# Expert gate and up products in three f32r passes instead of one f32 product, with two shared chunks moved in among the experts

**Trace summary.** The page is one execution under the profiler, slowest core; times in us unless marked ns, Lnnn a source line. Parts: engine busy times, 40 slices in busy tenths (PEclk is TensorE's granted clock), DMA queues, the critical chain, the costliest instruction groups (busy, mean ns, idle before and its releaser), DMA issues.

```text
span 201.7 us, 3025 instructions
## 1 busy us (share of the span) xinstructions
PE 186.1 (92%) x928; PEld 145.0 (72%) x928; DVE 114.4 (57%) x294; ACT 78.1 (39%) x182; POOL 130.3 (65%) x152
## 2 busy tenths in 40 slices
PE   4998899999889989899999999999999997999990
PEld 4975667668577968677777776777777776888860
DVE  0649998996999995543353332233332332238895
ACT  2611690066246856124544333444344433711110
POOL 4899997999979940677787777777777334100000
PEclk9999999999999999999999999999999999999998
DMA  4759999997000798333899999999632111399602
GB/s 134 286 155 344 408 326 357 386 379 222 7 0 0 240 287 285 90 111 108 242 285 306 314 319 301 303 303 301 211 102 93 64 45 51 70 360 347 209 0 104
DMA packets 22511, 42.64 MB, mean 211 GB/s; under 512 B 3142, under 2 KB 15915, under 8 KB 22496
## 3 DMA queue, kind: packets, MB, share of 16 engines
q1 hardware_dynamic: 18848, 34.10, 51.2%
q0 software_dynamic: 3072, 8.08, 12.8%
q10 hardware_dynamic: 576, 0.27, 0.5%
HBM read 32.24 MB, written 10.51 MB: 212 GB/s over the span
## 4 chain that ended last, share of the span: by engine, by line
PE 52%; DVE 23%; POOL 10%; DMA 7%; issue 5%; ACT 2%; DVEq 0%; POOLq 0%; ACTq 0%
PE banks L1111 14%; PE banks L1132 11%; PE banks L1032 8%; DMA y_scratch<-toep,row_to 7%; PE banks L1045 6%; PE banks L913 4%; DVE oT L651 3%; POOL kv L277 3%; DVE x_sb L889 3%; PE banks L1099 3%; DVE prod L643 3%; PE banks L1123 3%; POOL prod L331 2%; PE banks L941 2%; DVE prod L641 2%
## 5 line engine op out<-in xcount | busy, mean ns | idle before, releaser
L372 POOL DMA_INDIRECT y_scratch<-toep,row_to x32 | 33.4, 1044 | 16.8 <-issue 8.9
L367 POOL DMA_INDIRECT toep<-z_scratch,row_of x32 | 31.3, 980 | 17.1 <-DVE row_of L735 7.6
L795 DVE TENSOR_TENSOR act_u<-act_g,banks 128x176 f32<-128x176 f32 x32 | 10.8, 338 | 41.4 <-ACT act_g L516 41.4
L941 PE MATMUL banks<-kv,toep 128*128 128x384 f32 x64 | 26.5, 496 | 2.3 <-DVE prod L643 2.3
L1111 PE MATMUL banks<-wgu,xeT 128*128 128x352 f32 x80 | 27.0, 460 | 0.0
L277 POOL TENSOR_TENSOR kv<-ctxT 128x512 f32<-128x512 f32 x24 | 24.2, 1040 | 3.0 <-DMA ctxT<-in_ctx 3.0
L1045 PE MATMUL banks<-sdn,sa 128*128 128x256 f32 (+1 forms) x96 | 23.1, 384 | 0.7 <-DVE sa L780 0.7
L522 ACT ACTIVATE toep<-banks 128x256 f32<-128x256 f32 x32 | 12.3, 383 | 27.3 <-DMA y_scratch<-toep,row_to 14.5
L1132 PE MATMUL banks<-wdn,toep 88*128 88x256 f32 x80 | 20.9, 383 | 1.0 <-DVE toep L801 1.0
L801 DVE COPY toep<-banks 88x256 f32<-88x256 f32 x32 | 13.4, 420 | 14.2 <-PE banks L1123 14.2
L1045 PEld LDWEIGHTS banks<-sdn,sa 128*128 128x128 f32 (+1 forms) x96 | 17.7, 189 | 4.0 <-DVE sa L780 1.2
(11 more groups left out here) (134 smaller groups left out, 337.1 us busy)
## 6 DMA issues: line engine op xcount, KB each, us to landing
wgu<-in_w_gate_up SPq DMA_DIRECT2D x10, 704.0 KB
kv<-in_w_gate_up SPq DMA_DIRECT2D x6, 704.0 KB
y_scratch<-xnT SPq DMA_DIRECT2D x1, 4096.0 KB, 23.8
kv<-y_scratch SPq DMA_DIRECT2D x8, 512.0 KB, 7.4
wdn<-in_L_ffn_w_down SPq DMA_DIRECT2D x10, 352.0 KB
kv<-in_L_ffn_w_down SPq DMA_DIRECT2D x6, 352.0 KB
toep<-t_scratch SPq DMA_DIRECT2D x3, 512.0 KB, 5.4
wgu<-in_sw_gate_up SPq DMA_DIRECT2D x2, 704.0 KB, 7.2
```

Of the source, the lines that this page charges most:

```text
L367: nc.gpsimd.indirect_dma_start(xe[:, e % RX], None, z_dram, bass.IndirectOffsetOnAxis(ap=row_of[:, e:e + 1], axis=0)).then_inc(in_xe[e % R ...
L372: nc.gpsimd.indirect_dma_start(y_dram, bass.IndirectOffsetOnAxis(ap=row_to[:, e:e + 1], axis=0), ye[:, e % RY], None, bounds_check=TOPK * ...
L941: T.matmul(o, toep[:, h, 0:P], pairs, start=True, stop=False)
```

**Timings so far.**

| | before |
|---|---|
| median of three runs | 203.09 us |
| the profiled execution, and its span | 203.58 us, 201.7 us |
| TensorE busy, whole span | 186.1 us (92%) |
| GpSimd busy, whole span | 130.3 us (65%) |
| VectorE busy, whole span | 114.4 us (57%) |
| ScalarE busy, whole span | 78.1 us (39%) |
| 130 to 150 us: TensorE, VectorE, ScalarE, GpSimd busy | 20.00, 5.71, 7.89, 15.43 us |
| granted TensorE clock | 1.00 up to 190 us |
| read-back of the results, slices from 176 to 192 us | 360, 347, 209 GB/s |
| longest groups on the experts' path | gate and up product 43.2 us (two groups), w_down product 20.9 us, gathers 31.3 us, scatters 33.4 us |

**Computes.**

```python
x = x + tanh(g_xattn[0]) * xattn(ctx, ctx, layernorm(x), ssm_kernel, D, 8)
# ffn, on hidden = layernorm(x), tokens T = 1024, E = 32 experts, K = 4, F = 176, FS = 704, CAP = 128
logits = xn @ w_router
w_topk, sel = top_k(softmax(logits), K)
buf[expert, slot] = xn[token]                       # up to 128 rows for each expert
g = einsum("ech,ehf->ecf", buf, w_gate)             # the products that the change touches
u = einsum("ech,ehf->ecf", buf, w_up)
y = einsum("ecf,efh->ech", silu(g) * u, w_down)
out[token] += y[expert, slot] * w_topk
sh = silu(xn @ sw_gate) * (xn @ sw_up) @ sw_down    # shared expert
out = out + sigmoid(xn @ w_shared_gate) * sh
x = x + tanh(g_ffn[0]) * (hidden + out)
```

**Modification.** The experts' gate and up weights (704 columns for each expert) are split by ScalarE into an f32r copy (`ex_w`) and by VectorE into the rest, weights minus copy (`ex_wlo`); the transposed rows (256 columns) are split in the same way (`ex_xT`, `ex_xlo`). TensorE then makes three f32r products (high by high, high by low, low by high) where it made one in f32. The gate and up of chunks 6 and 7 of the shared expert are put among the experts (iterations 12, 15, 18 and 21), in one PSUM bank that gate and up take in turn; behind the experts only chunks 8 to 11 are left of the gate and up products. Some orders are exchanged: four fewer warm-up transposes, the first unit ahead of the first transposes, other queues for three early loads, `sh_mul(2)` and `sh_mul(4)` earlier on VectorE, `sh_dn(2)` earlier on TensorE.

```diff
@@ -35,7 +35,7 @@
     NP = E // 2
     SLOTS, OWN = 7, 4
     RX, RY = 8, 4
-    WARM = 40
+    WARM = 36
     OWN_Q = 3
     CH = -(-FS // P)
     rows_of = lambda i: min(P, FS - i * P)
@@ -109,7 +109,8 @@
         sa = sb("sa", [P, 2, QT])
         act_g = sb("act_g", [P, 2, F])
         act_u = sb("act_u", [P, 2, F])
-        xeT = sb("xeT", [P, 2, 2, P])
+        xes = [sb(n, [P, 2, 2, P], F32R) for n in ("xeT_hi", "xeT_lo")]
+        wgs = [sb(n, [P, 2, 2, 2, F], F32R) for n in ("wgu_hi", "wgu_lo")]
 
         zeros = xnT[:, 0, 0:D // P].rearrange("p b t -> p (b t)")
 
...
@@ -183,6 +185,9 @@
         B_GATE = (bank[2], bank[0])
         B_UP = (bank[6], bank[1])
         B_ACC = (bank[4], bank[5])
+        ALONG = {CH: (12, 15), CH + 1: (18, 21)}
+        gate_bank = lambda v: bank[6] if v in ALONG else B_GATE[v % 2]
+        up_bank = lambda v: bank[6] if v in ALONG else B_UP[v % 2]
 
         PAIRS = LAST // 2
         on_pool = (1, 5, 7, 8, 9, 10, 13, 14)
@@ -201,10 +206,10 @@
         @block.sync
         def _(sp):
             sp.dma_start(x_sb[:, 0:GB], x[:, 0:GB]).then_inc(in_x[0], 16)
-            sp.dma_start(ctxT[:, 0, 0], ctx[0, :, 0]).then_inc(in_ctx[0], 16)
+            sp.dma_start(skip_sb[:], skip[:, 0:QH]).then_inc(in_skip, 16)
+            sp.dma_start(toep[:, 0:2], ker[:, 0:2]).then_inc(in_toep[0], 16)
             sp.dma_start(taps_sb, taps).then_inc(in_taps, 16)
             sp.dma_start(taps_skip, skip[0:1].rearrange("o h -> h o")).then_inc(in_taps, 16)
-            sp.dma_start(toep[:, 0:2], ker[:, 0:2]).then_inc(in_toep[0], 16)
             sp.dma_start(toep[:, 2:QH], ker[:, 2:QH]).then_inc(in_toep[1], 16)
             sp.dma_start(ctxT[:, 0, 1:], ctx[0, :, 1:]).then_inc(in_ctx[1], 16)
             sp.dma_start(x_sb[:, QB:B], x[:, QB:B]).then_inc(in_x[2], 16)
...
@@ -501,13 +506,19 @@
                 if v >= 2:
                     act.wait_ge(sa_ready, v - 1)
                 at = slice(m, 2 * m) if v % CH == CH - 1 else slice(0, m)
-                A(sg[at, v % 2], B_GATE[v % 2][0:m], ACT.Silu).then_inc(ssilu_done, 1)
+                A(sg[at, v % 2], gate_bank(v)[0:m], ACT.Silu).then_inc(ssilu_done, 1)
 
             def ex_xT(e):
                 act.wait_ge(xt_done, e + 1)
                 if e >= 2:
                     act.wait_ge(gu_done, e - 1)
-                A(xeT[:, e % 2].rearrange("p c t -> p (c t)"), bank[2 + e % 2][:, 0:2 * P], ACT.Copy).then_inc(x_ready, 1)
+                A(xes[0][:, e % 2].rearrange("p c t -> p (c t)"), bank[2 + e % 2][:, 0:2 * P], ACT.Copy).then_inc(x_ready, 1)
+
+            def ex_w(e):
+                act.wait_ge(in_w[e // 2 % SLOTS], 32 * (e // 2 // SLOTS + 1))
+                if e >= 2:
+                    act.wait_ge(gu_done, e - 1)
+                A(wgs[0][:, e % 2], slot_gu(e // 2 % SLOTS)[:, e % 2], ACT.Copy).then_inc(whi_ready, 1)
 
             def ex_silu(e):
                 act.wait_ge(gu_done, e + 1)
@@ -567,6 +578,8 @@
             sh_silu(4)
             sh_silu(5)
 
+            ex_w(0)
+            ex_w(1)
             ex_xT(0)
             for t in range(E + 2):
                 if t + 1 < E:
@@ -575,10 +588,15 @@
                     ex_silu(t)
                 if t >= 2:
                     ex_y(t - 2)
+                if t + 2 < E:
+                    ex_w(t + 2)
                 if t == 4:
                     stage(1)
+                for v in ALONG:
+                    if t == ALONG[v][0]:
+                        sh_silu(v)
             exps()
-            for v in range(CH, 2 * CH):
+            for v in range(CH + 2, 2 * CH):
                 sh_silu(v)
 
         @block.vector
...
@@ -793,6 +811,20 @@
                 if e >= 2:
                     dve.wait_ge(at_done, e - 1)
                 V.tensor_tensor(act_u[:, e % 2], act_g[:, e % 2], bank[e % 2][:, F:2 * F], ALU.mult).then_inc(a_ready, 1)
+
+            def ex_xlo(e):
+                dve.wait_ge(x_ready, e + 1)
+                if e >= 2:
+                    dve.wait_ge(gu_done, e - 1)
+                V.tensor_tensor(xes[1][:, e % 2].rearrange("p c t -> p (c t)"), bank[2 + e % 2][:, 0:2 * P],
+                                xes[0][:, e % 2].rearrange("p c t -> p (c t)").bitcast(F32), ALU.subtract).then_inc(xlo_ready, 1)
+
+            def ex_wlo(e):
+                dve.wait_ge(whi_ready, e + 1)
+                if e >= 2:
+                    dve.wait_ge(gu_done, e - 1)
+                V.tensor_tensor(wgs[1][:, e % 2], slot_gu(e // 2 % SLOTS)[:, e % 2], wgs[0][:, e % 2].bitcast(F32),
+                                ALU.subtract).then_inc(wlo_ready, 1)
 
             def ex_aT(e):
                 dve.wait_ge(at_done, e + 1)
...
@@ -858,23 +890,33 @@
             norms(1)
             gains(1)
             place(0)
+            sh_mul(2)
             choose(1)
-            sh_mul(2)
             place(1)
             sh_mul(3)
+            sh_mul(4)
             slot_rows()
             arguments()
             shared_gate()
-            sh_mul(4)
             sh_mul(5)
             sh_y(0)
+            ex_wlo(0)
+            ex_xlo(0)
+            ex_wlo(1)
             for t in range(E + 1):
+                if t + 1 < E:
+                    ex_xlo(t + 1)
                 if t < E:
                     ex_mul(t)
                 if t >= 1:
                     ex_aT(t - 1)
+                if t + 2 < E:
+                    ex_wlo(t + 2)
                 if t == 5:
                     stage_lo(1)
+                for v in ALONG:
+                    if t == ALONG[v][1]:
+                        sh_mul(v)
 
             count = [0]
 
@@ -890,18 +932,16 @@
                                                op0=ALU.mult, op1=ALU.add).then_inc(added, 1)
                         count[0] += 1
 
-            sh_mul(CH)
             weights()
-            sh_mul(CH + 1)
-            sh_mul(CH + 2)
             dve.wait_ge(sy_read, QB)
             add_rows(0)
+            sh_mul(CH + 2)
+            add_rows(2)
             sh_mul(CH + 3)
-            add_rows(2)
+            add_rows(4)
             sh_mul(CH + 4)
-            add_rows(4)
+            add_rows(6)
             sh_mul(CH + 5)
-            add_rows(6)
             dve.wait_ge(added, count[0])
             sh_y(1)
 
...
@@ -1013,9 +1053,14 @@
                     pe.wait_ge(unit_read, PAIRS - 1)
                 if v >= 2:
                     pe.wait_ge(sa_ready, v - 1)
-                if v == CH:
-                    pe.wait_ge(x_ready, E)
-                if v == CH + 1:
+                if v in ALONG and 1 in parts:
+                    pe.wait_ge(ssilu_done, v + 1)
+                elif v in ALONG:
+                    pe.wait_ge(sa_ready, v)
+                if v == CH + 2:
+                    pe.wait_ge(sa_ready, CH + 2)
+                    pe.wait_ge(xlo_ready, E)
+                if v == CH + 3:
                     pe.wait_ge(a_ready, E)
                 if i == CH - 1:
                     for c in range(2):
@@ -1025,11 +1070,11 @@
                     last.then_inc(gate_done, 1)
                     return
                 for n in parts:
-                    to, done = ((B_GATE, gate_done), (B_UP, up_done))[n]
+                    to, done = ((gate_bank(v), gate_done), (up_bank(v), up_done))[n]
                     first = (i * P, FS + FS % P + i * P)[n]
                     for c in range(2):
                         for k, (w, a) in enumerate(PARTS):
-                            last = T.matmul(to[v % 2][0:m], sgu[w][:, c, first:first + m], xs[a][:, c],
+                            last = T.matmul(to[0:m], sgu[w][:, c, first:first + m], xs[a][:, c],
                                             start=(c == 0 and k == 0), stop=(c == 1 and k == 2))
                     last.then_inc(done, 1)
 
@@ -1048,10 +1093,11 @@
                         last.then_inc(acc_done, 1)
                 last.then_inc(sdn_done, 1)
 
-            prepare_T(0)
             for w in range(PAIRS):
                 g, k = divmod(w, PAIRS // Q)
                 unit(2 * w)
+                if w == 0:
+                    prepare_T(0)
                 unit(2 * w + 1)
                 if w == 5:
                     prepare_T(1)
...
@@ -1094,22 +1140,23 @@
                     pe.wait_ge(rows_ready, 2)
                     pe.wait_ge(sa_ready, CH - 1)
                 else:
-                    pe.wait_ge(x_ready, e - 1)
+                    pe.wait_ge(xlo_ready, e - 1)
                 for c in range(2):
                     last = T.transpose(bank[2 + e % 2][:, c * P:(c + 1) * P], xe[:, e % RX].rearrange("p (d c) -> p c d", c=2)[:, c], ident[:])
                 last.then_inc(xt_done, 1)
 
             def ex_gu(e):
                 u = e % 2
-                pe.wait_ge(x_ready, e + 1)
-                pe.wait_ge(in_w[e // 2 % SLOTS], 32 * (e // 2 // SLOTS + 1))
+                pe.wait_ge(xlo_ready, e + 1)
+                pe.wait_ge(wlo_ready, e + 1)
                 if e < 2:
```

(24 more changed lines are left out.)

**Outcome.** Slower: a run takes 1.8% more time than it did.

The changed kernel takes 208.32 us in the median of four runs (206.31 to 209.81), the kernel before 202.79 us beside it. The ratio is 1.018, with a 95% interval of 1.010 to 1.027: slower by some 2%. Two of the four runs, at 209.7 and 209.8 us, belong to a slower state of the chip and stand outside the ratio, which rests on the other two, at 206.3 and 207.0 us.

The account below looks back on a forecast made before the run. TensorE and GpSimd were taken to bound the experts, GpSimd setting the pace at 2.60 us per expert while it gathers. Sum: 203 + 19 - 5 - 1 = 216 us, less a little: 215 us, 8 times in 10 between 205 and 222.

Parts of the forecast that it names:

- the gains elsewhere: Outside GpSimd's gathers and scatters: the tail 5 us less and the start perhaps 1 us less.
- This step of the prediction: Among the experts: a VectorE subtraction with both operands in SBUF halts GpSimd nearly as long as VectorE works.
- The term for the halts: First to last gather: 0.7 us lost per subtraction, GpSimd's expert 3.3 us instead of 2.60, 19 us over some 27.
- The single row read: At 101.44 us: a 1,024-column subtraction of 1.21 us, with the scatter under it taking 2.17 us instead of 1.02.
- The tail: After the experts: chunks 6 and 7 taken in earlier, end set by read-back and last additions, 5 us less.
- TensorE's saving: Experts' gate and up: about 0.94 us instead of 1.19, 8 us in all, mostly room for chunks 6 and 7.
- Behind the last gather: Experts after the last gather: TensorE's pace of about 2.3 us holds again, with little gained.
- The start: Start of the kernel: a gain of perhaps 1 us.
- Splitting the first weights: Start of the experts: costs gate and up 2.5 us, which GpSimd's queue hides.
- The rival: GpSimd among the experts: long scatter a chance of its queue, expert keeps 2.60 us, kernel 197 us; chance of faster 0.14.

**Why the prediction was right in its direction and wrong in its size.**

The forecast was 215 us (205 to 222), some 6% more than before; measured were 208.3 us, some 2% more. The direction and its cause were right, the size was not. That the time lies in the stated range is in part luck, since two errors went against each other: the loss on GpSimd was put 13 us too high, and the gains elsewhere 3.6 us too high.

**The cause.** The splitting of the experts' weights on VectorE subtracts two SBUF tensors of 704 columns, 0.89 us per expert, and such a subtraction halts GpSimd, whose gathers and scatters pace the experts. The stretch from first to last gather grew from 68.76 to 74.68 us, with GpSimd's idle stretches still at 0.30 us; these 5.9 us, less 2.4 us of gains elsewhere, are the 3.5 us by which the span grew. An unused subtraction of this kind, put alone into the kernel before, makes it 2.9% slower (first to last gather 73.94 us); the same with one operand in PSUM makes it neither slower nor faster (0.999, 0.996 to 1.002). The changed kernel in which only the first two experts' weights are split takes 69.82 us from first to last gather and is level with the kernel before (1.004, 0.999 to 1.009). This step of the prediction, read from one scatter of 2.17 us under a subtraction of 1.21 us, was right.

The Trainium skill says in SBUF — State Buffer, section "Who interferes with whom", that a VectorE instruction with two SBUF inputs contends with a GpSimd instruction that reads SBUF, and that one with at most one SBUF input, outside VectorE's two-port modes, does not; both runs with an unused subtraction agree, 208.78 us with two SBUF inputs and 202.68 us with one. The same section tells of a probe in which such an instruction did not stall DMAs that GpSimd issues; here, with indirect DMAs that take their row numbers from SBUF, it did, by 0.64 us at a gather that took 1.62 us instead of 0.98, and the measurement decides.

**The step that failed.** The term for the halts was mis-sized. The prediction took about 0.7 of the 0.83 us of each subtraction for time that GpSimd loses, 19 us over 27 of them. Measured were 5.9 us, 0.22 us for each, as the growth of the stretch from first to last gather. GpSimd is not halted for as long as the two overlap: a subtraction that begins 0.21 us after a gather leaves it at 0.98 us, and one that begins 0.10 to 0.12 us before it makes it 1.62 to 1.65 us. In nearly all cases only the moment about 0.12 us behind GpSimd's start counts, and what is lost is the rest of the subtraction from there. With two such moments in 2.6 us, 0.89 us of subtraction and on average half of it left, chance alone would give an estimated 2 x 0.89 / 2.6 x 0.89 / 2 = 0.30 us per expert, near the 0.22 measured and far from 0.7. The single row read could have raised the doubt: a case where the subtraction happened to begin 0.06 us after the scatter shows nearly the largest possible loss (1.15 of its 1.21 us) and not the mean.

**The tail.** The prediction gave 5 us for the shared expert's gate and up that moved ahead, holding that the read-back and the last additions would end the kernel. From the last scatter to the end it became only 1.66 us shorter, 28.05 for 29.71. The read-back is not what ends it: but for one addition VectorE begins to add at 184.95 us, when the second block has landed, and from there to 199.8 us works without a gap, four times 3.25 us of additions less the first of them, and a multiplication behind each. In the kernel before, VectorE waited for TensorE to finish chunk 8 before it added anything:

```profile
180.86 0.69 DVE L780 TENSOR_TENSOR sa<-kv,banks 128x512 f32<-128x512 f32 x1 [3.48 <-PE banks L1032]
181.46 3.25 DVE L889 SCALAR_TENSOR_TENSOR x_sb<-kv,w_tok,x_sb 128x256 f32<-128x256 f32 x8
```

From 181.46 us, 9.5 us behind the last scatter, VectorE's additions and multiplications took 17.9 us there, with two waits of 0.6 us for TensorE among them. In the changed kernel they begin 7.8 us behind the last scatter and take 17.8 us, with one wait of 1.29 us. So the 1.7 us by which it begins sooner are all that was won. With the chunks put back behind the experts the kernel took 207.65 us, the same within the spread of the runs. The new order of VectorE's work moreover gives some away: the multiplication of chunk 11, put behind the last additions, leaves VectorE waiting 1.29 us for TensorE; with the old order the tail is 26.2 us in the trace and the kernel takes 205.79 us, a gain in the whole time that is not clear of the noise.

**TensorE's saving.** Gate and up of an expert fell from 1.19 to 0.97 us as forecast (0.94), and as forecast it bought next to nothing while GpSimd gathers. Behind the last gather it was to bring little, and brought 0.3 us. The start brought 0.45 us where 1 was given. Splitting the first weights held the first gate and up product up by 1.2 us, to 89.22 us, where 2.5 was forecast.

The sum as it came out, in spans: 201.7 - 0.45 + 5.92 - 0.31 - 1.66 = 205.2 us. The rival, that the long scatter had nothing to do with the subtraction and the kernel would end at 197 us, is refuted twice: the halt is real, and the changed kernel with the splitting stopped behind the first two experts still takes 204.66 us in the median (202.43 to 206.26), since the 6 us of gains that it counted on were not there.

**What to carry to other kernels.**

Before work is put on an idle engine, ask which instructions of the full engine it can halt: here VectorE had room for it, and the loss appeared on GpSimd, as longer instructions without any new idle time. Give a VectorE instruction beside GpSimd's indirect DMAs one operand in PSUM where possible. And before work is moved off an engine's tail, add up the other engine's work from the first wait that the move doesn't touch: where that is a row without gaps, only the wait ahead of it can be won.

**What was not expected of the hardware.**

- A VectorE subtraction with two SBUF operands halts an indirect DMA instruction of GpSimd if it covers a moment about 0.12 us after that instruction's start; GpSimd then ends as late as if it had begun 0.12 us before VectorE's end (a gather of 0.98 us took 1.62, under a subtraction that ended 0.77 us after its start). An overlap that begins 0.21 us after GpSimd's start cost neither engine anything (gathers of 0.98 us, subtractions of 0.89). Where both began within 0.02 us of each other, three times, GpSimd was not halted and the subtraction was longer by 0.02 to 0.05 us. A few cases stand against it: four in the run with the unused subtraction were halted although the subtraction began 0.13 to 0.28 us late.
- An f32r product of 352 columns costs about 0.16 us. The six of an expert take 0.97 us, against 1.19 us for the one f32 product in two halves.
- Idle times of TensorE of 1.6 and 3.5 us were followed by some 3 us at a granted clock near 0.5. Since other engines set the pace there, the trace doesn't show what that cost.
